# First stage of a transformer layer rebuilt around 512-token stripes

## The edit

The own stripes now come first, then the key stripes in the order 10 to 15, 0 to 9. A stripe of 512 tokens is loaded by one transfer of 2 MB into one of two buffers. VectorE takes mean and variance with bn_stats and bn_aggr, GpSimd forms the reciprocal root with a power, ScalarE applies the normalisation. Transposes write bf16 PSUM tiles, three in rotation. K/V heads 0 and 1 are computed only for stripes 10 to 15 (the attention reads no others), V comes straight out token-major, and both heads of a pair are evicted at once. The gate's product is token-major as well, and the top two are picked for all 16 blocks at once.

```diff
     def a_sync(sync):
...
+        for u in range(NU):
+            b = u % 2
+            if u >= 2:
+                sync.wait_ge(a_app, 4 * (u - 1))
+                if u - 2 < 4:
+                    sync.wait_ge(a_lo, 4 * (u - 1))
+            sync.dma_start(xt[:, b * 4096:(b + 1) * 4096].rearrange("p (i c) -> p i c", i=4),
+                           stripe_src(u)).then_inc(d_x[b], 16)
...
+            if u >= 4:
+                k = u - 4
+                s = KEY_ORDER[k]
+                if k >= 2:
+                    sync.wait_ge(a_kev, k - 1)
+                sync.dma_start(coskS[:, b * 512:(b + 1) * 512],
+                               cosk_d[:, s * 512:(s + 1) * 512]).then_inc(d_cos[b], 16)
+                sync.dma_start(sinkS[:, b * 512:(b + 1) * 512],
+                               sink_d[:, s * 512:(s + 1) * 512]).then_inc(d_cos[b], 16)
...
     def a_scalar(scalar):
...
+                    scalar.activation(xntm[:, at:at + 1024], xt[:, at:at + 1024], AF.Identity,
+                                      bias=nb[:, b * 4 + i:b * 4 + i + 1],
+                                      scale=rstd[:, b * 4 + i:b * 4 + i + 1]).then_inc(a_app, 1)
...
     def a_vector(vector):
...
+        def stats(u, i):
...
+            for h in range(2):
+                ins = vector.bn_stats(st6[:, b * 48 + i * 12 + h * 6:b * 48 + i * 12 + h * 6 + 6],
+                                      xt[:, at + h * 512:at + h * 512 + 512])
...
+        def evac(u, i, dst, of_lo=0):
+            t = tp_index(u, i, of_lo)
+            vector.wait_ge(a_tp, t + 1)
+            vector.tensor_copy(dst, TPs[t % 3][:, :].rearrange("p (dc t) -> p dc t", dc=DC)).then_inc(a_ev, 1)
...
+        def keys(u):
...
+            for pair in ((23, 1) if s >= 10 else (23,)):
...
+                vector.wait_ge(a_kv, n_kv[k] + (1 if pair == 23 else 2))
                 vstep(vector.tensor_copy(kraw[:, :], KP[:, :]))
...
+                vstep(vector.tensor_copy(Vd.rearrange("p (t k c) -> p t k c", k=2, c=65)[:, :, :, 0:64],
+                                         VP[:, :].rearrange("p (t k c) -> p t k c", k=2, c=64)))
+            vector.sem_inc(a_kev, 1)
...
+        for u in range(NU):
+            if u < 4:
+                vector.wait_ge(a_rstd, u + 1)
+                for i in range(4):
+                    x32(u, i)
+            if u + 1 < NU:
+                for i in range(4):
+                    stats(u + 1, i)
+            if u < 4:
+                for i in range(4):
+                    lo(u, i)
...
+            if u >= 5:
+                keys(u - 1)
+            if u == 5:
+                routing()
+        keys(NU - 1)
...
     def a_tensor(tensor):
...
+        def transposes(src, at, t):
+            if t >= 3:
+                tensor.wait_ge(a_ev, t - 2)
+            for dc in range(DC):
+                mm = tensor.transpose(TPs[t % 3][:, dc * 128:(dc + 1) * 128],
+                                      src[:, at + dc * 128:at + (dc + 1) * 128], id_sb[:, :])
+            mm.then_inc(a_tp, 1)
...
+        def keys(u):
...
+            tensor.wait_ge(a_ev, tp_index(u, 3) + 1)
+            if k:
+                tensor.wait_ge(a_kev, k)
+            for pair in ((23, 1) if s >= 10 else (23,)):
+                KP, VP, wc = (KP23, VP23, 128) if pair == 23 else (KP01, VP01, 0)
+                for dc in range(DC):
+                    tensor.matmul(KP[:, :], wk_sb[:, dc * 256 + wc:dc * 256 + wc + 128],
+                                  fm[:, fb + dc * 512:fb + (dc + 1) * 512],
+                                  start=(dc == 0), stop=(dc == DC - 1))
+                for i in range(4):
+                    for dc in range(DC):
+                        mm = tensor.matmul(VP[:, i * 128:(i + 1) * 128],
+                                           fm[:, fb + dc * 512 + i * 128:fb + dc * 512 + (i + 1) * 128],
+                                           wv_sb[:, dc * 256 + wc:dc * 256 + wc + 128],
+                                           start=(i == 0 and dc == 0), stop=(dc == DC - 1),
+                                           skip_group_check=True)
+                mm.then_inc(a_kv, 1)
...
+        for u in range(NU):
+            for i in range(4):
...
+                transposes(xntm, at, tp_index(u, i))
...
+                    if 1 <= u <= 4:
+                        gate(u - 1)
...
+            if u >= 5:
+                keys(u - 1)
+        keys(NU - 1)
```

More of the change, by code:

```diff
@@ L108, in build_nc, with v_cols @@
     sqd = ab.enter_context(nc.sbuf_tensor("sqd", [128, OWN], BF16))
-    K01 = ab.enter_context(nc.sbuf_tensor("K01", [128, L], BF16))
+    K01 = ab.enter_context(nc.sbuf_tensor("K01", [128, 24 * 128], BF16))
     K23 = ab.enter_context(nc.sbuf_tensor("K23", [128, L], BF16))
-    Vt = [ab.enter_context(nc.sbuf_tensor(f"V{k}", [128, 64 * 65], BF16)) for k in range(KV)]
+    V01 = ab.enter_context(nc.sbuf_tensor("V01", [128, 24 * 130], BF16))
+    V23 = ab.enter_context(nc.sbuf_tensor("V23", [128, 64 * 130], BF16))
+    def v_cols(kv, kc):
+        at = (kc if kv >= 2 else kc - 40) * 130 + (kv % 2) * 65
+        return (V23 if kv >= 2 else V01)[:, at:at + 65]
     d_setup = sem("d_setup")
@@ L115, in build_nc @@
     d_x = [sem("d_x0"), sem("d_x1")]
[L116 to L119, removed]
+    d_cos = [sem("d_cos0"), sem("d_cos1")]
+    a_init = sem("a_init")
+    a_mv = sem("a_mv")
     a_rstd = sem("a_rstd")
-    a_xn = sem("a_xn")
-    a_hi = sem("a_hi")
-    a_hiev = sem("a_hiev")
+    a_rself = sem("a_rself")
+    a_x32 = sem("a_x32")
+    a_app = sem("a_app")
     a_lo = sem("a_lo")
[L125 to L130, removed]
+    a_tp = sem("a_tp")
+    a_ev = sem("a_ev")
+    a_kv = sem("a_kv")
+    a_kev = sem("a_kev")
+    a_sh = sem("a_sh")
     a_gate = sem("a_gate")
-    a_logit = sem("a_logit")
-    a_ltm = sem("a_ltm")
-    a_ltmev = sem("a_ltmev")
+    a_dl = sem("a_dl")
     a_exp = sem("a_exp")
@@ L138, in build_nc @@
     a_gpev = sem("a_gpev")
+    KEY_ORDER = list(range(10, 16)) + list(range(10))
+    NU = 4 + 16
+    n_kv = [0]
+    for s in KEY_ORDER:
+        n_kv.append(n_kv[-1] + (2 if s >= 10 else 1))
     a_sc = ExitStack()
@@ L149, in build_nc @@
     ghi = a_sb("ghi", [128, 64], BF16)
-    ghi32 = a_sb("ghi32", [128, 64], F32)
     glo = a_sb("glo", [128, 64], BF16)
[L152 to L159, removed]
+    id32 = a_sb("id32", [128, 128], F32)
+    desc = a_sb("desc_sb", [128, 128], F32)
+    coskS = a_sb("coskS", [128, 1024], BF16)
+    sinkS = a_sb("sinkS", [128, 1024], BF16)
+    xt = a_sb("xt", [128, 2 * 4096], F32)
+    xntm = a_sb("xntm", [128, 2 * 4096], BF16)
+    lotm = a_sb("lotm", [128, 4096], BF16)
+    lofm = a_sb("lofm", [128, 4096], BF16)
+    fm = a_sb("fm", [128, 2 * 4096], BF16)
     kraw = a_sb("kraw", [128, 512], BF16)
@@ L163, in build_nc @@
     rt2 = a_sb("rt2", [128, 512], BF16)
[L164 to L174, removed]
+    st6 = a_sb("st6", [128, 2 * 48], F32)
+    mv = a_sb("mv", [128, 2 * 8], F32)
+    ve = a_sb("ve", [128, 8], F32)
+    nm = a_sb("nm", [128, 8], F32)
+    mhalf = a_sb("mhalf", [128, 4], F32)
+    rstd = a_sb("rstd", [128, 8], F32)
+    nb = a_sb("nb", [128, 8], F32)
     ltm = a_sb("ltm", [128, 128], F32)
@@ L177, in build_nc @@
     probs = a_sb("probs", [128, 128], F32)
+    eq = a_sb("eq", [128, 128], F32)
+    sel1 = a_sb("sel1", [128, 128], F32)
+    sel2 = a_sb("sel2", [128, 128], F32)
+    p2 = a_sb("p2", [128, 128], F32)
     maskd = a_sb("maskd", [128, 128], F32)
-    scr8 = a_sb("scr8", [128, 8], F32)
-    m1p = a_sb("m1p", [128, 16], F32)
-    m2p = a_sb("m2p", [128, 16], F32)
+    mx = a_sb("mx", [128, 16], F32)
     rsum = a_sb("rsum", [128, 16], F32)
     rrec = a_sb("rrec", [128, 16], F32)
-    TPs = [a_sc.enter_context(nc.psum_tensor("TP", [128, 1024], F32)),
-           a_sc.enter_context(nc.psum_tensor("TP2", [128, 1024], F32))]
@@ L195, in build_nc @@
-    NSTR = STRIPES + 4
-    def a_sync(sync):
[L198 to L217, removed]
@@ new lines, in build_nc @@
+    TPs = [a_sc.enter_context(nc.psum_tensor(f"TP{i}", [128, 1024], BF16)) for i in range(3)]
+    KP23 = a_sc.enter_context(nc.psum_tensor("KP23", [128, 512], F32))
+    KP01 = a_sc.enter_context(nc.psum_tensor("KP01", [128, 512], F32))
+    VP23 = a_sc.enter_context(nc.psum_tensor("VP23", [128, 512], F32))
+    VP01 = a_sc.enter_context(nc.psum_tensor("VP01", [128, 512], F32))
+    GP = a_sc.enter_context(nc.psum_tensor("GP", [128, 512], F32))
+    xn_r = xn[:, :].rearrange("p (dc t) -> p dc t", dc=DC)
@@ L223, in a_gpsimd @@
                          wv_d.rearrange("(dc p) c -> p dc c", p=128)).then_inc(d_wkv, 16)
+        gpsimd.memset(mhalf[:, :], -0.5).then_inc(a_rself, 1)
+        for u in range(NU):
+            b = u % 2
+            m3 = mv[:, b * 8:(b + 1) * 8].rearrange("p (i c) -> p i c", c=2)
+            gpsimd.wait_ge(a_mv, u + 1)
+            if u >= 2:
+                gpsimd.wait_ge(a_app, 4 * (u - 1))
+                if u - 2 < 4:
+                    gpsimd.wait_ge(a_x32, 4 * (u - 1))
```

(178 more changed lines are left out.)

189 lines of the change are left out of this document (37 added, 152 removed).

## The program it belongs to

```python
xn = layernorm(x)                                  # x: 2 x 8192 x 1024
q = xn @ Wq; k = xn @ Wk; v = xn @ Wv              # 16 query heads, 4 K/V heads of 64
q, k = rope(q), rope(k)
attn = softmax(q @ k.T / 8 + slope[h] * (j - i))   # linear bias towards late keys
a = (attn @ v) @ Wo
scores = softmax(xn @ gate_w.T)                    # 8 experts
w = top2(scores), the others zero
z = sum_e w[e] * W2[e] (y * silu(g)) + shared MLP  # y, g = split(W1[e] xn)
out = x + a + z
```

## Where the time went without the edit

| what | value |
|---|---|
| median of 3 runs | 4211.64 us (4209.2 to 4319.04) |
| the profiled execution | 4205.34 us, span of the slowest core 4203.8 us |
| PE, DVE, ACT busy | 72%, 29%, 34% of the span |
| 100 to 900 us: PE, DVE, ACT busy | 266, 434, 106 us of 800; granted clock 0.62 |
| 1300 to 2610 us: PE, ACT busy | 1127, 999 us of 1310; granted clock 0.89 |

### One profiled run, no edit

The page is one execution under the profiler, slowest core; times in us unless marked ns, Lnnn a source line. Parts: engine busy times, 40 slices in busy tenths (PEclk is TensorE's granted clock), DMA queues, the critical chain, the costliest instruction groups (busy, mean ns, idle before and its releaser), DMA issues. The chain is left out here.

```text
span 4203.8 us, 36080 instructions; the slowest of 8 cores (4196.2 to 4203.8 us)
## 1 busy us (share of the span) xinstructions
PE 3024.4 (72%) x12380; PEld 1140.7 (27%) x12536; DVE 1230.1 (29%) x1819; ACT 1430.0 (34%) x1561; POOL 21.4 (1%) x29
## 2 busy tenths in 40 slices
PE   2333333222778888977888889599999999999972
PEld 1111111111112222221122222144444444444432
DVE  4555555553210010022100100133333233322236
ACT  1111111100557788945578889111000100010000
POOL 0000000000000000000000000000000000000000
PEclk8666566555768899987589999799999999999985
DMA  3111111102000000010000000530221122121016
GB/s 81 55 58 45 59 54 45 40 30 40 0 1 0 1 1 1 1 40 0 0 1 1 1 1 1 110 51 16 46 45 31 20 41 45 31 35 26 1 39 202
DMA packets 63903, 136.10 MB, mean 32 GB/s; under 512 B 4456, under 2 KB 26984, under 8 KB 63728
## 3 DMA queue, kind: packets, MB, share of 16 engines
q0 software_dynamic: 22432, 52.45, 7.7%
q1 hardware_dynamic: 41296, 81.34, 6.0%
HBM read 169.43 MB, written 16.78 MB: 44 GB/s over the span
## 5 line engine op out<-in xcount | busy, mean ns | idle before, releaser
L649 ACT ACTIVATE PT_B<-PS_B,alibi_sb 128x1024 bf16<-128x1024 f32 x626 | 694.1, 1109 | 381.3 <-PE PS_B L589 381.3
L589 PE MATMUL PS_B<-Qpair,K 64*128 64x512 bf16 x1252 | 431.1, 428 | 156.7 <-ACT PT_B L649 135.6
L644 ACT ACTIVATE PT_A<-PS_A,alibi_sb 128x1024 bf16<-128x1024 f32 x428 | 476.5, 1113 | 101.5 <-PE PS_A L581 92.8
L795 PE MATMUL PA<-xn,w1sb 128*128 128x512 bf16 x1881 | 438.8, 390 | 27.5 <-DVE wbc L829 22.3
L545 PE MATMUL PVB<-PT_B,V 128*65 128x512 bf16 x1252 | 433.0, 432 | 0.8 <-issue 0.8
L795 PE MATMUL PB<-xn,w1sb 128*128 128x512 bf16 x1882 | 421.9, 379 | 2.0
L362 PE MATMUL TP<-id_sb,xntm 128*128 128x128 bf16 x640 | 80.9, 306 | 470.1 <-DVE xntm L286 342.3
L821 ACT ACTIVATE gact<-PA 128x1024 f32<-128x1024 f32 x60 | 61.4, 1023 | 864.5 <-PE PA L795 864.5
L235 ACT ACTIVATE lns<-vvs,eps_sb 128x1 f32<-128x1 f32 x80 | 23.5, 294 | 779.7 <-DVE vvs L269 779.7
L541 PE MATMUL PVA<-PT_A,V 128*65 128x512 bf16 x856 | 274.3, 403 | 10.9 <-ACT PT_B L649 10.9
L581 PE MATMUL PS_A<-Qpair,K 64*128 64x512 bf16 x856 | 272.0, 400 | 4.7 <-ACT PT_A L644 4.5
(11 more groups left out here) (131 smaller groups left out, 2283.5 us busy)
## 6 DMA issues: line engine op xcount, KB each, us to landing
xt<-xb SPq DMA_DIRECT2D x64, 512.0 KB, 3.6
w1sb<-w1t POOLq DMA_DIRECT2D x10, 3072.0 KB, 22.7
w2sb<-w2t POOLq DMA_DIRECT2D x10, 1536.0 KB, 13.2
xt<-xown SPq DMA_DIRECT2D x16, 512.0 KB, 3.5
zacc<-zst SPq DMA_DIRECT2D x16, 512.0 KB, 2.7
zin<-zacc SPq DMA_DIRECT2D x16, 512.0 KB, 4.8
xtb<-xown SPq DMA_DIRECT2D x16, 512.0 KB, 5.6
out<-osb SPq DMA_DIRECT2D x16, 512.0 KB, 3.2
```

The costliest lines, as they stand in the source:

```text
L589: mm = tensor.matmul(PS_B[:, st * 512:(st + 1) * 512], Ksrc[64:128, kc * 128:(kc + 1) * 128], Qpair[64:128, st * 512:(st + 1) * 512], star ...
L644: scalar.activation(PT_A[:, buf:buf + 1024], PS_A[:, :], AF.Exp, bias=alibi_sb[:, hA * 64 + kc:hA * 64 + kc + 1]).then_inc(b_eA, 1)
L649: scalar.activation(PT_B[:, buf:buf + 1024], PS_B[:, :], AF.Exp, bias=alibi_sb[:, hB * 64 + kc:hB * 64 + kc + 1]).then_inc(b_eB, 1)
L795: mm = tensor.matmul(Px[:, st * 512:(st + 1) * 512], w1sb[:, wcol:wcol + 128], xn[:, xcol:xcol + 512], start=(dc == 0), stop=(dc == DC - 1))
```

## Measured

The kernel now needs 11.2% less time.

The changed kernel takes 3737.46 us in the median of ten runs; its ratio to the kernel before is 0.8884, 95% interval 0.8846 to 0.8922. The forecast was 3900 us with a range from 3790 to 3985: faster was right, and the time lies 53 us under the range.

The account below looks back on a forecast made before the run. The prediction took engine waits and exposed loads, not VectorE's own work, to bound the changed first stage: 379 + 143 + 124 + 27 + 33 us gives 706 against 998, hence 3920, taken as 3900 us, range 3790 to 3985.

Parts of the forecast that it names:

- That the stage is a chain and VectorE never its full limit: First stage before the change: engines hand one 128-token tile to each other in turn; that chain bounds it, no engine is full.
- The exposed load: Key stripes: the next 2 MB load stands behind the table-buffer wait, about 11 us, exposed some 13 times, 143 us.
- The key rounds without the load: First stage's key stripes: about 20.5 us with one K/V pair, 29 with two; 10 x 20.5 + 6 x 29 = 379 us.
- The evictions at the fp32 price: VectorE in each key stripe: four evictions take 4.9 us; bf16 PSUM might make them shorter.
- The own stripes, 31 us each, 124 in all: First stage's four own-token stripes: 31 us each, 124 us together.
- Start and tail: Ends of the first stage: start 27 us; last keys, routing and tail 33 us.
- The later stages keep their time: Everything after the first stage, which ended at about 998 of 4204 us: time unchanged.
- The route to a slower kernel: First stage: eight cores' 2 MB loads over 35 us, TensorE's clock sinking; stage 1050 us, kernel 4265; slower 0.01.

## Looking back

### Why the forecast had the direction right and the size too small

The main cause, outright: the first stage was one chain along VectorE, and the change shortened it from 998 to 533 us, by less work and fewer waits in about equal parts. 245 of the 465 us are VectorE work that is gone or moved (530 to 285 us busy), and 220 us are waits of VectorE. Three steps lead from the one kernel to the other:

- In the kernel before, with the next tile's sum merely placed ahead of this tile's eviction, a tile went from 6.2 to 3.9 us, the stage from 998 to 836 us and the kernel from 4212 to 4042 us, at the same instructions (ratio 0.9616). So order counts and not only work: 162 us.
- With that order, bf16 PSUM for the transposes, V computed token-major, and the ten unused K/V pairs left out, the stage took 657 us and the kernel 3862 (ratio 0.917): 178 us more.
- The changed kernel's stage takes 533 us (ratio 0.8884): the last 124 us lie in the own stripes (186 to 73 us) and the tail (47 to 23), less 12 that the start grew. Its key stripes take no less than in the step before (404 against 402 us), because each waits for its load; with the load issued first they took 293.

Point by point:

- **That the stage is a chain and VectorE never its full limit: right.** VectorE is busy 285 of 533 us after it, as it was 530 of 998 before.
- **The exposed load, 143 us (2 MB at 11 us, 13 times): right in mechanism, a little large.** VectorE waited 121.0 us for the key stripes' x, in 14 waits. With only the load issued ahead of the wait for the table buffer, that wait was 5.3 us and the kernel took 3621.5 us instead of 3737. A load of 2 MB takes 8.3 us; one of 512 KB had taken 3.5. The Trainium skill, "DMA: Bandwidth & Descriptors", section "Rules for kernel authors", advises loads of 1 MiB or more for bandwidth, and to issue them early and wait late. The trace agrees with both halves: the large load moves 253 GB/s (2 MB in 8.3 us) against 150 (512 KB in 3.5 us), and issued early it cost 5.3 us of waiting instead of 121.
- **The key rounds without the load, 379 us (20.5 with one pair, 29 with two): the waits named rightly, the sum too large.** They took 283 us (404 less 121). A one-pair round took 25.5 us with a load wait of 9.9, so 15.6 without it; a two-pair round 31.0 with a wait of 10.2, so 20.8. The step that failed is the overlap of TensorE's K and V with VectorE's evictions. The forecast put all four evictions (4.9 us) on the round and what is left of its 20.5, 5.6 us, behind them; from the first eviction to the end of V it was 6.5 us (387.55 to 394.00), because TensorE began K while VectorE still evicted, and because K and V took 4.8 us (5.6 in the next round) and not 8 times 0.41 and as much again. V's row in the kernel before has 67.9 us for 256 matmuls, 0.27 each; the 412 ns beside it are the length of one, and they overlap. Added one behind the other, the forecast's own terms give 21.5 us (5.8, 4.9, 6.6, 4.2) and not 20.5. The second pair was put at 8.5 us more and added 5.2, 1.1 of it in a longer wait for the first pair: TensorE computed it in 3.8 us (1.89 and 1.95) while VectorE worked on the first pair's keys, and VectorE did not wait for it.
- **The evictions at the fp32 price, 4.9 us a stripe: too large, they took 2.6.** The forecast kept the old price in the sum and only mentioned that bf16 might be shorter. The Trainium skill, "VectorE: DVE Perf Modes", section "The perf-mode tier table" with its part "Why PSUM operands drop a tier", says that a copy with a PSUM operand runs up to twice as fast, and for fp32 at single rate. The trace agrees: 1225 ns for 1024 fp32 columns, 692 ns for bf16 with nothing else changed. With bf16 PSUM alone the kernel before went from 4212 to 4164 us (ratio 0.9891) and its stage was 44 us shorter. There each eviction stood in the chain; in a key round of the changed kernel only the first of four does, so the price itself explains about 0.55 us of a round there, by estimate (1.23 less 0.68).
- **The own stripes, 31 us each, 124 in all: the term that failed outright.** They took 73 us, 18 each, with VectorE busy for 67 of them. The forecast gives no row for the number. Eight bf16 evictions a stripe are 4.3 us cheaper than at the fp32 price, 17 over four; for the other 34 us there is no working to check. Before the change the own stripes took 249 us, and 186 in the kernel before with the new order, bf16 PSUM, token-major V and the unused pairs left out. Of the 113 us between that and the changed kernel, 46 are VectorE's work, 22 of them two fp32 conversions (11.1 us each), and most of the rest are two waits: 20.4 us for each tile's second transposes and 29.7 us, 7.4 a stripe, for the gate's product, for which the changed kernel waits 1.5 us in all. Its 96 gate matmuls of a stripe take 2.7 us, behind the next stripe's first transposes.
- **Start and tail, 60 us: right in sum**, 33 and 23.
- **The later stages keep their time: right**, 3202.6 us against 3205.7.
- **The route to a slower kernel** needed loads of over 35 us. In the stage the loads of 2 MB took 8.3 us in the median with all eight cores loading, the longest 22.8, and the granted clock over the key stripes stayed at 0.66, so nothing of it came.

The terms and what they missed by, key rounds 96, own stripes 51, load 22, start and tail 4, give 173 us: 706 forecast for the stage, 533 measured. The 404 us hold 5 us of the last own evictions and 8 of the routing; with these moved to their terms the misses are 109, 46, 22 and, the other way, 4. The forecast of 3900 had set aside 20 us for shorter evictions, and was short by the rest.

Leaving K/V heads 0 and 1 out where nothing reads them was a small part of the changed kernel: computing them again there cost 46 us. What is not settled is how the own-stripe gain divides between the token-major gate, the dropped fp32 copies, the move of work to ScalarE and the deeper overlap, and how the 178 us of the second step divide between token-major V and the unused pairs, beyond the 44 of bf16 PSUM alone; they were not run apart.

### What to carry to other kernels

When no engine is full, follow the one that every hand-over passes through, and add up its work and its waits; changing the order of its queue can pay as much as removing work. When loads are made large, look at what stands ahead of them in the issuing queue: one wait for a small table's buffer held back each 2 MB load here and cost 111 us of the stage. Price each stretch by its own rows, the smallest too, before adding it to a sum, and add up the steps that wait for each other, not all the steps of one engine and then the wait behind them.

### What the hardware showed

- Many narrow matmuls cost about as much as few wide ones. V token-major, 32 matmuls of 128 columns with 32 weight loads, took 1.95 us and K, 8 matmuls of 512 columns, 1.89 us where both ran at the higher clock. Behind an idle time of TensorE, K took 2.8 to 3.6 us and V 1.95 to 2.8, as the clock rose during the one or the other.
- In a two-pair round the first eight K matmuls took 3.62 us (0.43 us apart) when TensorE had idled for 9 to 19 us before the eight transposes ahead of them, and 1.89 us (0.21 us apart) for the second pair just behind. 512 columns in 0.43 and in 0.21 us are the two levels, 1.2 and 2.4 GHz. A round that keeps TensorE idle pays the lower one at its start each time: the granted clock over the key stripes is 0.66 both before and after.
- GpSimd's operations on 128x4 elements took 0.23 us in the key rounds and, while VectorE ran its subtraction of two tensors, 0.87 to 1.07 us in two own rounds; the power took 1.04 us and 1.80. The Trainium skill, "Advanced Engine Details and Errata", section "GPSIMD Details", says that GpSimd shares a read and a write interface with VectorE and conflicts with its instructions on two SBUF inputs. The trace agrees with that reading; no run here separates it.
